# Gate logits of a mixture of experts: four fp32r products of 4 rows, or fp32 products on four column strips

**Trace summary.** The page is one execution under the profiler, slowest core; times in us unless marked ns, Lnnn a source line. Parts: engine busy times, 40 slices in busy tenths (PEclk is TensorE's granted clock), DMA queues, the critical chain, the costliest instruction groups (busy, mean ns, idle before and its releaser), DMA issues.

```text
span 471.8 us, 10743 instructions
## 1 busy us (share of the span) xinstructions
PE 418.1 (89%) x4010; PEld 337.3 (71%) x4010; DVE 279.7 (59%) x798; ACT 270.8 (57%) x515; POOL 127.9 (27%) x213
## 2 busy tenths in 40 slices
PE   3956599698889999999999999999799997999997
PEld 1514478566676779878976897799668675768885
DVE  7856577477966327349632664157776556774652
ACT  4524367887576690273058335903778764877562
POOL 3003134243211063026007400723152432121000
PEclk9978579989999999999999999999899999999999
DMA  7945455546543300000010114203346565210212
GB/s 213 195 117 171 119 167 132 140 105 173 156 114 97 82 1 1 27 0 1 0 27 0 33 46 147 104 2 77 94 117 178 152 158 160 76 42 1 51 51 75
DMA packets 51570, 42.51 MB, mean 90 GB/s; under 512 B 33595, under 2 KB 43762, under 8 KB 51514
## 3 DMA queue, kind: packets, MB, share of 16 engines
q1 hardware_dynamic: 51450, 41.80, 32.7%
q10 hardware_dynamic: 68, 0.02, 0.0%
HBM read 33.20 MB, written 8.29 MB: 88 GB/s over the span
## 4 chain that ended last, share of the span: by engine, by line
PE 58%; DMA 10%; DVE 8%; ACT 7%; SPq 7%; issue 6%; POOL 3%; DVEq 0%; ACTq 0%; POOLq 0%
PE bank L1680 14%; PE bank L1698 4%; PE bank L1560 3%; PE s_pair L1518 3%; DMA KA<-qk_scratch 3%; SPq L685 3%; PE st_pair L1541 3%; DMA QA<-mT 3%; PE bank L1451 2%; PE s_pair L1458 2%; PE s_pair L1459 2%; PE s_pair L1462 2%; PE s_pair L1465 2%; PE st_pair L1458 2%; DMA hid<-mT 2%
## 5 line engine op out<-in xcount | busy, mean ns | idle before, releaser
L1251 DVE TENSOR_REDUCE mx<-s_pair 128x8 f32<-128x1024 f32 x62 | 75.7, 1221 | 43.5 <-PE s_pair L1518 43.1
L954 ACT ACTIVATE pr<-st_pair 128x1024 f32<-128x1024 f32 x64 | 65.6, 1025 | 30.8 <-PE st_pair L1541 30.4
L1680 PE MATMUL bank<-w_sb,hid 128*128 128x144 f32 x640 | 80.6, 286 | 1.0 <-DVE aT L1330 1.0
L1680 PEld LDWEIGHTS bank<-w_sb,hid 128*128 128x128 f32 x640 | 79.6, 190 | 1.8 <-DVE aT L1330 1.2
L1003 ACT ACTIVATE hid<-s_pair 128x512 f32<-128x512 f32 x40 | 23.3, 612 | 51.4 <-PE s_pair L1465 51.4
L1560 PE MATMUL bank<-pr,V 128*10 128x128 f32 x1024 | 41.7, 282 | 0.0
L1518 PE MATMUL s_pair<-KA,QA 81*128 81x128 bf16 x400 | 33.3, 230 | 7.5 <-DMA KA<-qk_scratch 4.9
L1541 PE MATMUL st_pair<-QA,KA 83*128 83x128 bf16 x416 | 34.0, 228 | 6.6 <-DMA QA<-mT 6.6
L783 POOL TENSOR_TENSOR rstd<-var_eps,minus_half 128x4 f32<-128x4 f32 x16 | 16.2, 1014 | 84.7 <-DVE var_eps L1205 84.6
L1518 PEld LDWEIGHTS s_pair<-KA,QA 81*128 81x128 bf16 x400 | 26.0, 103 | 13.1 <-issue 8.9
L822 POOL TENSOR_TENSOR xs<-xs,tmp 128x144 f32<-128x144 f32 x32 | 17.1, 533 | 67.3 <-DVE tmp L1272 42.1
(11 more groups left out here) (280 smaller groups left out, 951.1 us busy)
## 6 DMA issues: line engine op xcount, KB each, us to landing
QA<-qk_scratch SPq DMA_DIRECT2D x25, 324.0 KB
KA<-qk_scratch SPq DMA_DIRECT2D x75, 108.0 KB
qk_scratch<-parts SPq DMA_DIRECT2D x16, 288.0 KB, 3.7
g_att<-gate_scratch SPq DMA_DIRECT2D x16, 144.0 KB, 4.9
g_mlp<-gate_scratch SPq DMA_DIRECT2D x8, 288.0 KB, 3.6
hid<-qk_scratch SPq DMA_DIRECT2D x6, 324.0 KB
hid<-qk_scratch SPq DMA_DIRECT2D x18, 108.0 KB
qk_scratch<-parts SPq DMA_DIRECT2D x16, 96.0 KB, 3.4
```

The lines of the kernel that those rows point to most:

```text
L954: sc.activation(pr[:, Pn % 2, :], st_pair[:, :], ACT.Exp, scale=SCALE).then_inc(s["exp_s"], 1)
L1251: v.tensor_reduce(mx[:, HP * h:HP * (h + 1)], src[:, :].rearrange("p (h k) -> p h k", k=SEQ), AX.X, ALU.max).then_inc(s["max_s"], 1)
L1680: last = te.matmul(dst, hid[:, at:at + SEQ], w2_sb[:, MT1 * e + i, :], start=(i == 0), stop=(i == MT1 - 1))
```

**Old kernel.**

- median of 3 runs: 471.15 us (469.41 to 471.58)
- the profiled execution: 473.57 us, span 471.8 us
- granted clock, mean: 0.964
- PE, weight loads: 89%, 71% of the span
- DVE, ACT, POOL: 59%, 57%, 27%
- chain that ended last: PE 58%, DMA 10%, DVE 8%, ACT 7%, SP's queue 7%

**Task.**

```
xn = modulate(ln(x), sh_mlp, sc_mlp);  xf = xn.reshape(-1, C)
gate_logits = xf @ w_gate                      # (2048, 144) @ (144, 4)
topk_logits, topk_idx = top_k(gate_logits, 2)
gates = softmax(topk_logits)
cw = sum(one_hot(topk_idx, 4) * gates[..., None], axis=1)
hmid = gelu(einsum('tc,ech->eth', xf, w1) + b1)
eo = einsum('eth,ehc->etc', hmid, w2) + b2
x = x + g_mlp * einsum('te,etc->tc', cw, eo)
```

**Patch.** The logits are computed in fp32 from `h32` and `r32`, without the rounded parts. The weights `sg` and `sgr` are 32 columns wide, the gate's 4 and 28 of zeros, and are used as they were loaded; the rest channels are read from one copy only, since the other rows of `sgr` are zero. Each batch of a group has its own strip: its 4 logits land in partitions 32j to 32j + 3, its 128 tokens in columns 0 to 127. ACT copies 128x128, one transposition of 128x128 brings tokens to partitions, and DVE picks 4 of every 32 columns. The gate's rounding and splitting steps go, and `sgr` is loaded once instead of four times.

```diff
-        sg = sb("sg", [P, EXPERTS])
-        sgr = sb("sgr", [P, EXPERTS])
-        wg_hi = sb("wg_hi", [P, EXPERTS], F32R)
-        wg_lo = sb("wg_lo", [P, EXPERTS], F32R)
-        wg_r = sb("wg_r", [P, EXPERTS], F32R)
+        sg = sb("sg", [P, SLOT])
+        sgr = sb("sgr", [P, SLOT])
...
-        lgT = sb("lgT", [EXPERTS, GT])
+        lgT = sb("lgT", [P, SEQ])
...
+        NW1 = 16 * (2 + 2 * NS)
...
-            sp.dma_start(sg[:, :], w_gate[0:CM, :]).then_inc(s["ld_w1"], 16)
+            sp.dma_start(sg[:, 0:EXPERTS], w_gate[0:CM, :]).then_inc(s["ld_w1"], 16)
+            sp.dma_start(sgr[0:CR, 0:EXPERTS], w_gate[CM:C, :]).then_inc(s["ld_w1"], 16)
...
-                sp.dma_start(sgr[a:a + CR, :], w_gate[CM:C, :]).then_inc(s["ld_w1"], 16)
...
+            gp.memset(sg[:, :], 0.0)
             gp.memset(sgr[:, :], 0.0)
...
-                    act.wait_ge(s["ld_w1"], 16 * (1 + 3 * NS))
+                    act.wait_ge(s["ld_w1"], NW1)
...
-                    sc.copy(f1_hi[:, :], sf)
-                    last = sc.copy(wg_hi[:, :], sg[:, :])
+                    last = sc.copy(f1_hi[:, :], sf)
                 else:
-                    sc.copy(wg_r[:, :], sgr[:, :])
                     last = sc.copy(f1_r[:, :], sfr)
...
-                sc.copy(lgT[:, :], SMALL[0:EXPERTS, :]).then_inc(s["gl_c"], 1)
+                sc.copy(lgT[:, :], SMALL[:, 0:SEQ]).then_inc(s["gl_c"], 1)
...
-                    v.tensor_tensor(wg_lo[:, :], sg[:, :], wg_hi[:, :].bitcast(F32), ALU.subtract)
...
-                    v.scalar_tensor_tensor(wg_r[:, :], wg_r[:, :].bitcast(F32), low_slots[:, 0:1],
-                                           sgr[:, :], ALU.mult, ALU.add)
...
-                v.tensor_copy(lg[:, :, :].rearrange("p j e -> p (j e)"),
-                              SMALL[:, 0:G * EXPERTS]).then_inc(s["gate_s"], 1)
+                v.tensor_copy(lg[:, :, :], SMALL[:, SEQ:2 * SEQ].rearrange("p (j w) -> p j w", w=SLOT)[:, :, 0:EXPERTS]
+                              ).then_inc(s["gate_s"], 1)
...
-                product(SMALL[0:EXPERTS, :], wg_hi, wg_lo, wg_r, slice(0, EXPERTS)).then_inc(s["gl_mm"], 1)
+                if g == 0:
+                    pe.wait_ge(s["ld_w1"], NW1)
+                for w, src in ((sg, h32), (sgr, r32)):
+                    for j in range(G):
+                        last = te.matmul(SMALL[SLOT * j:SLOT * (j + 1), 0:SEQ], w[:, :], src[:, j * SEQ:(j + 1) * SEQ],
+                                         start=(w is sg), stop=(w is sgr))
+                last.then_inc(s["gl_mm"], 1)
...
-                for j in range(G):
-                    last = te.transpose(SMALL[:, j * EXPERTS:(j + 1) * EXPERTS],
-                                        lgT[:, j * SEQ:(j + 1) * SEQ], ident[0:EXPERTS, 0:EXPERTS])
-                last.then_inc(s["lg_T"], 1)
+                te.transpose(SMALL[:, SEQ:2 * SEQ], lgT[:, :], ident[:, :]).then_inc(s["lg_T"], 1)
```

**Forecast.** PE was taken to bound the kernel at layer 0's gate; 0.19 (products) + 0.42 (transposition) = 0.61 us per group, 2.45 over four groups, other edits nothing: 471.15 to 468.7 us, range 466.9 to 471.0.

**Effect.** Faster: a run takes 0.55% less time than it did.

| | before | after |
|---|---|---|
| median | 472.19 us (21 runs) | 469.51 us (21 runs) |
| ratio | | 0.9945, 95% interval 0.9922 to 0.9968 |
| profiled execution, span | 473.57 us, 471.8 | 469.88 us, 468.1 |

The forecast was 468.7 us, 2.45 us or 0.52% less. The measured median of 469.51 lies in its range; against the kernel before, measured anew, it is 0.55% less, 2.6 us (1.5 to 3.7). The ratios leave out the runs that took over 1.5% longer than the fastest of the same kernel; the medians are of all runs.

A forecast was written before the change was run, and what follows sets the result against it.

The forecast's parts named there:

- PE is the chain at the gate: Layer 0's MLP gate, all four groups: only PE's time counts, and what PE saves moves all that follows.
- The block of strips, 0.74 us: Gate logits: strip products with their change of shape take 0.74 us for 0.93, saving 0.19 us per group.
- The transposition, 0.53 to 0.11: Gate logits back to tokens: one whole-array transposition costs 0.11 us for four small ones' 0.53, saving 0.42 per group.
- Edits at nothing: ACT and DVE copies, fewer loads, a memset and removed setup in attention count 0; the setup at most 0.7 us.
- Rival 1: Strip products at the gate: loads of 32 columns show, block 1.15 us, 0.8 saved in all, 470.3 us; chance 0.12.
- Rival 2: Layer 1's attention takes back group 3's gain; three groups count, 1.8 us saved, 469.3 us; chance 0.12.
- Rival 3: Strip products at the gate run one after another: block 2.05 us, 2.8 slower in all, 473.9 us; chance 0.05.
- Rival 4: Nothing of the change of shape shows at the gate: block 0.44 us, 3.6 saved in all, 467.5 us; chance 0.05.

The follow-up runs named there:

- five-fold products: The changed kernel with each group's eight strip products made five times over; measured 1.0098 of the kernel before.
- the two runs on one strip and on the whole array: Changed kernel with all four batches on strip 0, and the same with weights 128 columns wide, 124 of them zero; 478.39 and 473.03 us, single runs.
- eight-fold run: The changed kernel with the rounding and splitting of the gate's weights put back eight times over, results unread; measured 1.0028 of the kernel before.

**Why the prediction was right.**

- *PE is the chain at the gate*: shown. The profile after has PE back to back there, and the five-fold products came through one for one. That the first comparison came within 0.2 us of the forecast is luck: its interval reaches 1.1 us either way, and the two later ones gave 2.1 and 0.8 us.
- *The block of strips, 0.74 us*: 1.23 - 0.47 = 0.76, from four steps of 0.11 and a change of shape, which the two runs on one strip and on the whole array measured apart (0.26, expected 0.29). The saving is 0.16 per group for 0.19.
- *The transposition, 0.53 to 0.11*: 0.43 saved, 0.42 expected. The runs split it into 0.23 to 0.27 for the change of shape and the rest for three transpositions fewer. That each group keeps one such change, which moves from the transposition to the products, is what the profile after shows.
- *Edits at nothing*: this step failed in part. I took a transfer for the chain of that stage from one row, which ends at 115.00. Of the four removed steps it covers only the first (ACT's at 112.91); the others stood at 116.70, 119.32 and 122.53. None of them was on the chain of the kernel before, where other work and a second transfer held it (start us, us, what):

```profile
116.29 0.56 PE bank L1560 x16
...
119.78 5.89 DMA KA<-qk_scratch
```

But it is not so in every execution, as the changed kernel's chain shows; the eight-fold run puts up to about 0.4 us on the setup. It is inside the 0.7 that was named as the price without cover, and inside the noise of the result.
- *Rival 1*, loads of 32 columns that show: excluded by the 16 loads in 0.37 us and starts no further apart than expected. By the Trainium skill (TensorE: Matmul & The Clock Gate, Part 3, "The mechanism") a load overlaps running products only where its row group differs, and all strips use all rows; the trace again says otherwise, with eight loads from 195.93 to 196.17 beside strip products that started at 195.80. The same section also lets a load into a background weight buffer go ahead; whether these did so, no run here shows.
- *Rival 2*: the five-fold run gave nothing back. The profiles before and after cannot tell: the lead of 3.97 us behind the gate falls to 2.6 in layer 1's attention and is 3.7 at the end, and two executions of the changed kernel shift against each other by 1.0 us there. *Rival 3*: excluded; strips made serial cost 2.52 us for the 1.23 of the changed kernel. *Rival 4*: excluded, the change of shape shows at 0.26.

**What to carry to other kernels.**

Count PE work from start to start, and look for work that uses part of the array between whole-array work: here a block on strips paid 0.26 us around its body, and four transpositions of 4 rows cost more than four of 128. Not all such work carries the price: the four fp32r products with 4 weight columns that the change took out stood among whole-array products at 0.23 us each, and their distance of 1.40 in groups 1 to 3 is six plain products. Why they had no such price was not tried. So measure it in the trace of the kernel at hand. Spread a few weight columns over the strips and bring the results back in one full-size transposition. And before an edit is counted at nothing because a transfer covers it, look whether the chain passes through that transfer in more than one execution.

**What the runs showed of the hardware.**

Executions of one program differ by up to 2% here (464.29 to 473.19 us for the changed kernel). Much of it arises in stages that the change does not touch, such as this one. Busy time by stretch, 24 to 42 us from the start, with the granted clock behind POOL's time; first the kernel before:

```profile
24.00:29.00 5.00, 0.00 (x0) 0.00 (x0) 3.70 (x21) 0.00 (x0) 1.01 (x1) 0.73 0.39 93
29.00:33.00 4.00, 3.93 (x11) 1.82 (x12) 1.86 (x9) 1.50 (x4) 0.00 (x0) 0.50 0.28 86
33.00:42.00 9.00, 7.41 (x43) 4.08 (x42) 6.01 (x10) 5.64 (x11) 1.66 (x2) 0.99 0.63 180
```

Then the changed kernel:

```profile
24.00:29.00 5.00, 0.00 (x0) 0.00 (x0) 3.70 (x19) 0.03 (x1) 1.01 (x1) 0.82 0.40 83
29.00:33.00 4.00, 3.50 (x11) 1.78 (x12) 2.29 (x11) 1.50 (x4) 0.00 (x0) 0.50 0.65 161
33.00:42.00 9.00, 9.00 (x25) 3.23 (x26) 3.19 (x4) 2.90 (x6) 0.00 (x0) 0.56 0.58 171
```

In both, PE stood idle from 24 to 29 us and then worked at 0.50, the 1.2 GHz level. From 33 to 42 us the clock was 0.99 in one execution, the 2.4 GHz level, and 0.56 in the other, mostly still the lower one, though PE was busy all 9 us of it. At the end of this stretch the same products stood 3.5 us later in the changed kernel's execution (42.41 against 38.89); a product ahead of the gate of group 0 stood 1.6 earlier (153.85 against 155.44), before any of the gate's own gain. This is why 2.4 us needed so many runs, and why the trace's distances settle here what the times can't.
